# Row maxima by blocks of 128 keys in full chunks, with a changed projection and token order

## The chip, the cores and the metric

The program runs on one core of a Trainium2 chip. The core has TensorE (PE: matrix products into PSUM), VectorE (DVE), ScalarE (ACT), GpSimd (POOL), and SyncE (SP), which issues most DMAs; the engines run their own instruction streams and wait for each other by semaphores. The metric is the time of one execution on the device, in microseconds.

## The reference

Four sequences of 1,024 tokens with 128 features pass two layers. The first is causal attention with 16 heads of 8 features and a bias linear in the distance, then a gated feed-forward network with two more hidden layers; the second is a gated linear scan along the sequence, then a shared expert and one of eight routed experts for each token. A layer norm stands behind each of the four.

```python
qkv = x @ W_qkv.T
scores = einsum('bhqd,bhkd->bhqk', q, k) * scale - slopes * rel
scores = where(causal_mask, finfo.min, scores)
out = einsum('bhqk,bhkd->bhqd', softmax(scores), v)
x = layernorm(x + out @ W_o.T)
h = silu(x @ w1) * (x @ w2)
x = layernorm(x + gelu(gelu(h @ h1) @ h2) @ w3)
gate, val = sigmoid(x @ W_in[:D] + b), x @ W_in[D:] + b
state[t] = (1 - gate[t]) * state[t - 1] + gate[t] * tanh(val[t] @ W_s + b_s)
x = layernorm(x + x + state @ W_o + b_o)
y = shared(x) + expert[argmax(x @ Wg)](x)
x = layernorm(x + y)
```

## The kernel before

**Projection** (`project`). Eight pieces of 512 tokens; of each piece, q and k are made as 128 x 512 products in PSUM and split into three bf16 parts that add up to the float32 value. ScalarE copies the product out in full and its high part (lines 419 and 420), DVE subtracts the high part and casts the rest to the middle part (437, 439), POOL subtracts that for the low part (384). The parts go to DRAM and come back as rows, one DMA line for each head, with the constants of the distance bias and of the mask beside them.

**Attention** (`attend`). Sixteen iterations of four heads of one sequence. An iteration has 12 steps, one for each block of 128 keys against a half of 512 queries: four for the first half, eight for the second. A step is: scores of two heads in two halves of PE's rows (line 627), one chunk of maxima, scores of the other two heads, one more chunk, the product of the probabilities with the values of two steps before (644), the remaining chunks. ScalarE exponentiates two heads at a time (710); on the steps that cross the diagonal POOL sets what lies above it to zero (585). The exponent's shift is the row's maximum, and it has to be known before the first score, since two of the score product's 64 rows add it. So the maxima are found ahead: the *chunks* of a later iteration, products of a query block with up to 512 keys in a ring of three PSUM banks (606), with mask products of 64 columns added on the diagonal (612), are reduced by DVE to one column per head (732). There are 40 chunks an iteration, in the order of query blocks; an early query block has few keys, so its chunk takes two heads by 128 or 256 columns, or 384 columns of one; 3 or 4 chunks fall in each step.

The maxima of keys 512 and later stand in a second table and are joined with the first at step 3 (`join_max`, 738). PE then transposes the table (619, `turn_max`, step 5), DVE splits it into two bf16 parts (745, 747, `split_shift`), and SP writes them into the query rows of the next iteration with four DMAs (533, `store_shift`). PE waits for these at the head of each iteration (`shift_in`). SP also loads the rows of the iteration three ahead, in front of the shift. 66 chunks are made before the first iteration, 40 of it and 26 of the second. In the last two iterations DVE splits the weights of the later layers, whose raw loads SP issues behind the last shift.

**Token stage** (`token_layers`). Eight groups of 512 tokens pass the rest of the first layer, the scan and the router in a software pipeline; TOKEN_STEP lists the tasks of one turn of all engines by name, piece and the lag of the group. `hid1` and `hid2` are the two hidden layers' products, `mix` the attention output's projection, `scan_in`, `scan_mid` and `scan_out` the products in front of, within and behind the scan (1363), `turn1`, `turn2` transposes, `norm_mix` the pieces of a layer norm on DVE. `hidden_two` orders the products of `hid2`. The experts follow as a stage of their own.

## Time and profile before

| what | us |
|---|---|
| median of three runs | 1088.57 |
| lowest and highest | 1087.64, 1092.24 |
| the profiled execution | 1086.95 |
| its span, first to last instruction | 1085.2 |
| busy in the span: PE, DVE, ACT, POOL | 930.1, 823.7, 554.3, 313.2 |

The projection runs to about 45 us, the first iteration's first scores come at 82 us, the attention ends at 505, the token stage at 870; the experts fill the rest. Busy shares are means over these stages. A row's idle time is that of its engine just before it, and the name behind the arrow is what ended it. PE's clock is given as a share of 2.4 GHz: 1.00 is that level and 0.50 the 1.2 GHz level.

### The profile page before, as it was taken

To read this page: it belongs to the slowest core of one execution; us is meant where nothing else is said; L and a number is where in the kernel's file an instruction comes from. 1 tells how busy PE (TensorE), PEld (TensorE's weight loads), DVE (VectorE), ACT (ScalarE), POOL (GpSimd) and SP (SyncE) were. 2 spreads that over 40 slices of the span, in tenths; PEclk is the share of its full clock that TensorE was granted. 3 is DMA by queue.
4 is the path that set the end of the run, shared out by engine and by line. 5 is a ranking of instruction groups with operands and counts; after the bars stand their busy time and mean duration, and the time that the engine had idled before them with its cause. 6 is when DMAs were issued, how large, how long until landed. Compare 5 with 4: busy or idle time off the path is not lost. (4 is left out here: it accounts for less than half of the span.)

```text
span 1085.2 us, 21264 instructions
## 1 busy us (share of the span) xinstructions
PE 930.1 (86%) x6922; PEld 577.8 (53%) x6923; DVE 823.7 (76%) x2174; ACT 554.3 (51%) x861; POOL 313.2 (29%) x446
## 2 busy tenths in 40 slices
PE   6599999999999999985679988989899856689993
PEld 3333333333343333322457877878778745468882
DVE  5898999999999999967457878677787464367674
ACT  4306667767777777774444443434535411344441
POOL 5401222222222222242321523234232221232224
PEclk9658999999999999998799999999999986699997
DMA  4620000001011110044200000000000001312210
GB/s 162 224 74 19 32 32 32 32 32 33 33 35 36 33 33 22 3 135 170 83 1 10 31 1 30 1 29 29 1 20 1 20 20 58 128 43 66 63 44 29
DMA packets 30863, 51.08 MB, mean 47 GB/s; under 512 B 7576, under 2 KB 20376, under 8 KB 30384
## 3 DMA queue, kind: packets, MB, share of 16 engines
q1 hardware_dynamic: 27952, 43.04, 12.3%
q0 software_dynamic: 2816, 6.84, 1.8%
q8 instruction: 52, 0.85, 0.3%
q14 instruction: 43, 0.35, 0.1%
HBM read 34.36 MB, written 15.23 MB: 46 GB/s over the span
## 5 line engine op out<-in xcount | busy, mean ns | idle before, releaser
L710 ACT ACTIVATE probs<-ps_score 128x1024 f32<-128x1024 f32 (+3 forms) x384 | 289.9, 813 | 162.5 <-PE ps_score L627 161.4
L732 DVE TENSOR_REDUCE row_max<-ps_ring 128x1 f32<-128x512 f32 (+2 forms) x448 | 265.1, 643 | 29.3 <-PE ps_ring L606 16.9
L606 PE MATMUL ps_ring<-k_rows,q_rows 62*128 62x512 bf16 (+3 forms) x768 | 211.9, 349 | 24.8 <-DVE row_max L732 10.5
L585 POOL TENSOR_SCALAR_AFFINE_SELECT probs<-probs 128x256 f32<-128x256 f32 x256 | 106.5, 423 | 341.5 <-ACT probs L710 338.8
L606 PEld LDWEIGHTS ps_ring<-k_rows,q_rows 62*128 62x128 bf16 x768 | 64.5, 95 | 187.7 <-DVE row_max L732 109.0
L644 PE MATMUL ps_out<-probs,v_quad 128*16 128x512 f32 (+3 forms) x1536 | 162.7, 496 | 1.0 <-ACT out_rows L699 0.7
L627 PE MATMUL ps_score<-q_rows,k_rows 64*128 64x512 bf16 (+3 forms) x768 | 146.4, 331 | 9.0 <-ACT probs L710 8.4
L732 DVE TENSOR_REDUCE row_max_late<-ps_ring 128x2 f32<-128x256 f32 (+2 forms) x192 | 104.9, 594 | 4.5 <-PE ps_ring L612 2.8
L1101 PE MATMUL ps_pair<-x_t,upper_parts 128*128 128x512 f32 x288 | 95.8, 428 | 6.4 <-DVE x_t L1348 3.7
L612 PE MATMUL ps_ring<-mask 64*128 64x64 bf16 x1024 | 96.1, 196 | 0.0
L612 PEld LDWEIGHTS ps_ring<-mask 64*128 64x128 bf16 x1024 | 81.8, 100 | 26.2 <-issue 5.9
L1064 POOL TENSOR_TENSOR hid_a<-gated,hid_a 128x512 fp32r<-128x512 f32 x32 | 40.4, 1282 | 152.8 <-ACT hid_a L1235 152.8
L1101 PE MATMUL ps_hid<-hid_b,upper_parts 128*128 128x512 f32 x256 | 70.2, 427 | 1.3 <-ACT hid_b L1258 1.2
L627 PEld LDWEIGHTS ps_score<-q_rows,k_rows 64*128 64x128 bf16 x768 | 48.7, 93 | 39.6 <-ACT probs L710 28.5
L1101 PEld LDWEIGHTS ps_pair<-x_t,upper_parts 128*128 128x128 f32 x288 | 57.4, 205 | 22.8 <-DVE gated L1339 5.9
L1101 PE MATMUL ps_hid<-hid_a,upper_parts 128*128 128x512 f32 x256 | 66.2, 403 | 2.2 <-POOL hid_a L1064 1.5
L1246 ACT ACTIVATE x_t<-ps_turn 128x512 fp32r<-128x512 f32 x24 | 14.3, 598 | 94.9 <-PE ps_turn L1080 94.9
L1529 POOL DMA_INDIRECT out<-expert_normal,expert_out_ids x40 | 38.3, 958 | 78.8 <-DVE expert_normal L247 69.6
L1101 PEld LDWEIGHTS ps_hid<-hid_b,upper_parts 128*128 128x128 f32 x256 | 50.1, 201 | 17.3 <-ACT hid_b L1258 3.7
L1067 POOL TENSOR_TENSOR hid_b<-unsplit,hid_b 128x512 fp32r<-128x512 f32 x32 | 41.5, 1297 | 52.9 <-ACT hid_b L1258 52.7
L1621 ACT ACTIVATE expert_hid_t<-expert_ps_h 128x512 f32<-128x512 f32 x40 | 23.9, 598 | 63.7 <-PE expert_ps_h L1563 63.7
L1054 POOL DMA_INDIRECT slots<-group_slots,slot_at x32 | 31.2, 974 | 87.6 <-DVEq L1404 62.7
(184 smaller groups left out, 1566.4 us busy)
## 6 DMA issues: line engine op xcount, KB each, us to landing
qk_parts<-probs SPq DMA_DIRECT2D x8, 768.0 KB, 5.8
expert_rows<-slots SPq DMA_DIRECT2D x40, 128.5 KB, 2.1
sb_e<-in_e SPq DMA_DIRECT2D x2, 2048.0 KB, 10.6
q_rows<-qk_parts SPq DMA_DIRECT2D x32, 96.0 KB
k_rows<-qk_parts SPq DMA_DIRECT2D x32, 96.0 KB
q_rows<-qk_parts SPq DMA_DIRECT2D x32, 64.0 KB
k_rows<-qk_parts SPq DMA_DIRECT2D x32, 64.0 KB
x_g<-in_x SPq DMA_DIRECT2D x8, 256.0 KB, 3.3
```

The lines of the kernel that those rows point to most:

```text
L585: pool.affine_select(out=tile, in_=tile, compare_op=ALU.is_ge, fill=0.0, base=0, pattern=[[0, 2], [1, P]], channel_multiplier=-1).then_inc ...
L606: last = pe.matmul(out, q_rows[u][row(a, 0, MAX_ROWS), pair, qb * P:(qb + 1) * P], k_rows[u][row(a, 0, MAX_ROWS), pair, k0:k0 + nk], start ...
L612: last = pe.matmul(out[:, at:at + HALF], mask[row(a, 0, HALF), h, :], mask[row(a, 0, HALF), 2, 0:HALF], start=False, stop=h == 1)
L627: last = pe.matmul(ps_score[:, 2 * pair + a, span(s):GROUP], k_rows[u][row(a, 0, ROWS), pair, kb * P:(kb + 1) * P], q_rows[u][row(a, 0, RO ...
L644: last = pe.matmul(ps_out[32 * j:32 * j + VCOLS, span(s):GROUP], v_quad[u % 2][:, kb, j * VCOLS:(j + 1) * VCOLS], probs[:, s % (LAG + 1), ...
L710: act.activation(probs[:, s % (LAG + 1), 2 * pair:2 * pair + 2, span(s):GROUP], ps_score[:, 2 * pair:2 * pair + 2, span(s):GROUP], ACT.Exp ...
L732: dve.tensor_reduce(out, ps_ring[:, place[1], 0:len(heads) * nk].rearrange("p (m k) -> p m k", k=nk), axis=AX.X, op=ALU.max).then_inc(ring ...
L1054: pool.indirect_dma_start(n.slots[:, :], bass.IndirectOffsetOnAxis(slot_at[:, k:k + 1], 0), slots[:, k, :], None).then_inc(scattered, 16)
L1064: pool.tensor_tensor(hid_a[:, 1, m, :], gated[:, m % 2, :], hid_a[:, 0, m, :].bitcast(F32), ALU.subtract).then_inc(gated_split, 1)
L1067: pool.tensor_tensor(hid_b[:, 1, m, :], unsplit[:, m % 2, :], hid_b[:, 0, m, :].bitcast(F32), ALU.subtract).then_inc(hid_split, 1)
L1101: last = pe.matmul(out, (upper, lower)[weight][k][at], x[part], start=start and i == 0, stop=stop and i == len(parts) - 1)
L1529: pool.indirect_dma_start(n.out[:, :], bass.IndirectOffsetOnAxis(out_ids[:, k:k + 1], 0), normal[:, k, :], None).then_inc(scattered, 16)
```

## The change

The chunks are cut anew. The scores needed for the maxima are 36 blocks of 128 x 128 for each head, 144 an iteration; any four blocks of the same half of PE's rows make one chunk of 512 columns, so that there are 36 chunks, three in each step. Eight (kind D) hold the diagonal blocks of two query blocks of two heads; two of them, one for each half, are made together as a pair in steps 1, 3, 9 and 10, with mask products of four times 64 columns; they take two banks and are released one right after the other. The others (kind L) hold one or two spans of consecutive keys. DVE reduces every chunk to four block maxima in a table, and the join at step 6 reduces the table (8 columns for each query block and head) to the row maximum; transposition and split follow at step 8. 51 chunks stand ahead of the first iteration. The two heads of a score product are issued with the half first that the last chunk did not use. The weights are split in steps 9 to 11 of iteration 14 and 0, 1, 3, 4 of the last.

In the projection the loops are written out, ScalarE makes the middle part, DVE subtracts twice, the first time out of PSUM, and POOL takes no part. In the token stage `hid1` piece 1 and `scan_mid` stand earlier, `take` later, and `hidden_two` has another order.

```diff
...
+SPANS = [((1, 0, 1), (3, 0, 3)), ((2, 0, 2), (6, 4, 2)), ((4, 0, 4),), ((5, 0, 4),), ((5, 4, 1), (7, 4, 3)), ((6, 0, 4),), ((7, 0, 4),)]
...
+def max_chunks(pattern):
...
+    diagonal = iter([("D", a, x) for x in range(0, SEQ_TILES, 2) for a in range(2)])
+    plain = [iter([("L", j, k) for k in range(len(SPANS)) for j in (a, a + 2)]) for a in range(2)]
...
-MAX_JOIN, TURN_MAX = TURN_OUT[1] + 1, TURN_OUT[1] + 3
+MAX_JOIN, TURN_MAX = TURN_OUT[0], TURN_OUT[0] + 2
+STEP_PATTERN = ("LLL", "DDL", "LLL", "DDL", "LLL", "LLL", "LLL", "LLL", "LLL", "DDL", "DDL", "LLL")
+STEP_ORDER = [(MAX_JOIN + 1 + k) % NSTEPS for k in range(NSTEPS)]
+CHUNK_LIST = max_chunks("".join(STEP_PATTERN[s] for s in STEP_ORDER))
+NCHUNKS, RING_BANKS = len(CHUNK_LIST), 3
...
+class Chunk:
...
+            return table[:, at:at + 2, h:h + 5:4, DIAGONAL_COLUMNS[h]]
...
         def _(pool):
             ones = n.values[:, :, :].rearrange("p t (h c) -> p t h c", h=HEADS)[:, :, :, HDIM:VCOLS]
             pool.memset(ones, 1.0).then_inc(ones_set, 1)
...
-                    pool.tensor_tensor(low, rest[c][:, which, :], mid, ALU.subtract).then_inc(split, 1)
...
+                if t >= CHUNKS:
+                    pe.wait_ge(rested, 2 * (t - CHUNKS) + 2)
+                    pe.wait_ge(values_made, t - CHUNKS + 1)
...
-                    act.activation(full[c][:, which, :], ps[:, c, which, :], ACT.Copy, scale=scale)
...
+            def mid(t, u, c, which):
+                act.wait_ge(rested, 2 * t + which + 1)
+                act.activation(parts_of(u, c, which)[1], rest[c][:, which, :], ACT.Copy).then_inc(mid_made, 1)
+
+            for t, u, c in PIECES:
+                if c == 0 and t >= 2 * CHUNKS:
+                    act.wait_ge(parts_out[u], OUTS)
+                high(t, u, c, 0)
+                high(t, u, c, 1)
+                mid(t, u, c, 0)
...
-                    dve.tensor_tensor(left, full[c][:, which, :], high, ALU.subtract).then_inc(rested, 1)
...
-                    dve.tensor_copy(mid, left).then_inc(rested, 1)
...
+            def left(t, u, c, which):
+                dve.wait_ge(high_made, 2 * t + which + 1)
+                dve.scalar_tensor_tensor(rest[c][:, which, :], ps[:, c, which, :], SCALE[which], parts_of(u, c, which)[0],
+                                         ALU.mult, ALU.subtract).then_inc(rested, 1)
+
+            def low(t, u, c, which):
+                dve.wait_ge(mid_made, 2 * t + which + 1)
+                dve.tensor_tensor(parts_of(u, c, which)[2], rest[c][:, which, :], parts_of(u, c, which)[1],
+                                  ALU.subtract).then_inc(split, 1)
+
+            for t, u, c in PIECES:
+                left(t, u, c, 0)
+                if t:
+                    low(*PIECES[t - 1], 1)
+                left(t, u, c, 1)
+                low(t, u, c, 0)
+            low(*PIECES[-1], 1)
...
-        SPLIT_STEPS = [(ITERS - 2, TURN_MAX + 1 + k) for k in range(len(SPLIT_WEIGHTS) - 1)] + [(ITERS - 1, TURN_MAX)]
+        SPLIT_STEPS = [(ITERS - 2, s) for s in range(TURN_MAX + 1, NSTEPS)] + [(ITERS - 1, s) for s in (0, 1, 3, 4)]
...
+            def diagonal_products(i, u, r):
+
+                chunks = [Chunk(i, r + a) for a in range(2)]
+                banks = [take_bank("chunk", i, r + a) for a in range(2)]
+                for h in range(2):
+                    for chunk, bank in zip(chunks, banks):
+                        rows64 = row(chunk.half, 0, HALF)
+                        blocks = bank.rearrange("p (m k) -> p m k", k=P)[:, :, h * HALF:(h + 1) * HALF]
+                        pe.matmul(blocks, mask[rows64, h * P:(h + 1) * P], mask[rows64, 2 * P:2 * P + QUAD * HALF].rearrange("p (m k) -> p m k", k=HALF),
+                                  start=h == 0, stop=False)
+                for m in range(QUAD):
+                    for chunk, bank in zip(chunks, banks):
+                        j, qb, kb, _ = chunk.pieces[m]
+                        last = pe.matmul(bank[:, m * P:(m + 1) * P], q_rows[u][row(chunk.half, 0, MAX_ROWS), j // 2, qb * P:(qb + 1) * P],
+                                         k_rows[u][row(chunk.half, 0, MAX_ROWS), j // 2, kb * P:(kb + 1) * P], start=False, stop=m == QUAD - 1)
+                        if m == QUAD - 1:
+                            last.then_inc(max_scored, 1)
+                lane[0] = chunks[1].half
...
-                for a in range(2):
+                for a in (1 - lane[0], lane[0]):
...
+                    early = 2 if slots and Chunk(slots[0][0], slots[0][2]).kind == "D" else 1
...
+                chunk = Chunk(i, r)
+                dve.wait_ge(max_scored, chunk.made + 1)
+                bank = ps_ring[:, ring.bank["chunk", i, r], :].rearrange("p (x y k) -> p x y k", x=2, y=2)
+                dve.tensor_reduce(chunk.maxima(block_max[u % 2]), bank, axis=AX.X, op=ALU.max).then_inc(ring_read, 1)
+
...
+            def join_max(i, u):
+
+                dve.wait_ge(ring_read, ring.place["chunk", i, NCHUNKS - 1] + 1)
...
-                dve.tensor_tensor(late, late, top2[u % 2][:, :, :], ALU.max).then_inc(max_joined, 1)
+                blocks = block_max[u % 2][:, :, :, :].rearrange("p j (o h) c -> p j o h c", o=2)
+                dve.tensor_reduce(top[u % 2][:, :, :].rearrange("p j (h o) -> p j o h", o=2), blocks, axis=AX.X, op=ALU.max).then_inc(max_joined, 1)
...
+            for table in block_max:
+                dve.memset(table[:, :, :, :], LOWEST).then_inc(tables_set, 1)
...
+    ("rank", 0, -2), ("scatter", 0, -2), ("down_s", 0, -2), ("hid1", 1, 0), ("turn2", 0, -1), ("mix", 0, 1),
+    ("norm_mix", 0, 1), ("norm_mix", 1, 1), ("norm_mix", 2, 1), ("scan_in", 0, -1), ("hid1", 2, 0), ("scan_mid", 0, -1),
...
+                places = [(0, 0, range(HT - 1)), (0, 1, range(HT - 1)), (1, 0, range(HT - 1)), (0, 0, (HT - 1,)),
+                          (1, 0, (HT - 1,)), (1, 1, range(HT - 1)), (0, 1, (HT - 1,)), (1, 1, (HT - 1,))]
...
```

TensorE in the first iteration, steps 8 and 9: `ps_score` are scores, `ps_ring` chunks, `ps_out` the product with the values. Before:

```order
L606 MATMUL ps_ring<-k_rows,q_rows 128x512
L627 MATMUL ps_score<-q_rows,k_rows 128x384 x2
L606 MATMUL ps_ring<-k_rows,q_rows 128x128
L612 MATMUL ps_ring<-mask 128x64 x2
L606 MATMUL ps_ring<-k_rows,q_rows 128x128
L612 MATMUL ps_ring<-mask 128x64 x2
```

and after:

```order
L650 MATMUL ps_ring<-eye,row_max 32x128
L658 MATMUL ps_score<-q_rows,k_rows 128x384 x2
L627 MATMUL ps_ring<-mask 128x4x64 x4
L632 MATMUL ps_ring<-k_rows,q_rows 128x128 x8
L658 MATMUL ps_score<-q_rows,k_rows 128x384 x2
L613 MATMUL ps_ring<-k_rows,q_rows 128x256 x2
```

Before, a diagonal chunk of two heads by 128 columns had mask products of its own and stood as a single chunk between the scores; now one run of four masks and eight 128-column products, two banks, stands between the two pairs of scores, and the transposition of the maxima has moved in ahead of them.

VectorE around the join and the shift, first iteration; `row_max` is the table that is transposed, `shift` its split. Before:

```order
L759 TENSOR_TENSOR attn<-ps_ring,inverse 128x4x32
L732 TENSOR_REDUCE row_max_late<-ps_ring 128x1 x4
L738 TENSOR_TENSOR row_max<-row_max,row_max_late 128x4x4
L732 TENSOR_REDUCE row_max<-ps_ring 128x2 x4
L732 TENSOR_REDUCE row_max<-ps_ring 128x1 x2
L745 TENSOR_SCALAR shift<-ps_ring 32x128
L747 SCALAR_TENSOR_TENSOR shift<-ps_ring,shift 32x128
```

and after:

```order
L758 TENSOR_REDUCE block_max<-ps_ring 128x4 x12
L766 TENSOR_REDUCE row_max<-block_max 128x4x2x4
L783 RECIPROCAL inverse<-ps_ring 128x16
L787 TENSOR_TENSOR attn<-ps_ring,inverse 128x4x32
L758 TENSOR_REDUCE block_max<-ps_ring 128x4 x4
L758 TENSOR_REDUCE block_max<-ps_ring 128x2x2 x2
L773 TENSOR_SCALAR shift<-ps_ring 32x128
L775 SCALAR_TENSOR_TENSOR shift<-ps_ring,shift 32x128
```

Between join and shift there were six chunks and there are now one output (`inverse`, `attn`) and six chunks; join and shift stand three steps later, and all chunks are alike.

TensorE in the token stage, one group's turn in the steady loop; `ps_hid` with `hid_a` is `hid1`, with `hid_b` `hid2`, `ps_turn` with `x` `turn2`, `ps_tok` with `attn_t` `mix` and with `state` `scan_out`, `ps_pair` with `x_t` `scan_in` and with `val` `scan_mid`. Before:

```order
L1080 MATMUL ps_turn<-sb_eye,x 128x128 x4
L1087 MATMUL ps_tok<-sb_wo_t,attn_t 128x128 x4
L1101 MATMUL ps_hid<-hid_a,upper_parts 128x512 x8
L1101 MATMUL ps_pair<-x_t,upper_parts 128x512
L1101 MATMUL ps_pair<-x_t,lower_parts 128x512
L1101 MATMUL ps_pair<-x_t,upper_parts 128x512 x2
L1101 MATMUL ps_pair<-x_t,lower_parts 128x512
L1101 MATMUL ps_pair<-x_t,upper_parts 128x512
L1101 MATMUL ps_hid<-hid_a,upper_parts 128x512 x16
L1185 MATMUL ps_pair<-val,sb_ws_t 128x512
L1101 MATMUL ps_hid<-hid_b,upper_parts 128x512 x16
L1087 MATMUL ps_tok<-sb_wo_t,state 128x128 x4
```

and after:

```order
L1111 MATMUL ps_turn<-sb_eye,x 128x128 x4
L1118 MATMUL ps_tok<-sb_wo_t,attn_t 128x128 x4
L1132 MATMUL ps_pair<-x_t,upper_parts 128x512
L1132 MATMUL ps_pair<-x_t,lower_parts 128x512
L1132 MATMUL ps_pair<-x_t,upper_parts 128x512 x2
L1132 MATMUL ps_pair<-x_t,lower_parts 128x512
L1132 MATMUL ps_pair<-x_t,upper_parts 128x512
L1132 MATMUL ps_hid<-hid_a,upper_parts 128x512 x8
L1216 MATMUL ps_pair<-val,sb_ws_t 128x512
L1132 MATMUL ps_hid<-hid_a,upper_parts 128x512 x8
L1132 MATMUL ps_hid<-hid_b,upper_parts 128x512 x16
L1118 MATMUL ps_tok<-sb_wo_t,state 128x128 x4
```

Eight products of `hid1` (`hid_a`) have left the place between `mix` and `scan_in` and now stand ahead of the turn; of the sixteen that stood ahead of `scan_mid`, eight now stand behind it, between it and `scan_out`.

## Rows read from the trace of the kernel before

**Rows 1.** Busy us by stretch: length, PE, PEld, DVE, ACT, POOL, clock, DMA, GB/s.
```profile
60.00:80.00 20.00, 18.29 (x99) 7.79 (x98) 19.20 (x38) 0.00 (x0) 0.00 (x0) 0.50 0.22 77
110.00:440.00 330.00, 314.38 (x3317) 129.41 (x3314) 302.11 (x588) 234.53 (x325) 88.16 (x215) 1.00 0.10 32
```

**Rows 2.** Line 738, 110 to 440 us: count, min/median/max ns, first, last start.
```profile
L738 DVE TENSOR_TENSOR row_max<-row_max,row_max_late x13: 174/175/177, 121.3 to 438.9; 128x16 f32<-128x16 f32 x13
```

**Rows 3.** VectorE by form: count | busy us, mean ns | idle us before.
```profile
L732 DVE TENSOR_REDUCE row_max<-ps_ring 128x1 f32<-128x512 f32 x320 | 202.0, 682 | 28.0 <-PE ps_ring L606 16.9 <-PE ps_ring L612 9.5
...
L732 DVE TENSOR_REDUCE row_max_late<-ps_ring 128x1 f32<-128x384 f32 x64 | 31.2, 549 | 2.3 <-PE ps_ring L612 2.3
...
L732 DVE TENSOR_REDUCE row_max_late<-ps_ring 128x2 f32<-128x256 f32 x32 | 12.1, 419 | 0.0
...
L759 DVE TENSOR_TENSOR attn<-ps_ring,inverse 128x128 f32<-128x128 f32 x32 | 9.3, 291 | 1.1
...
L755 DVE RECIPROCAL inverse<-ps_ring 128x16 f32<-128x16 f32 x32 | 7.9, 247 | 2.7 <-PE ps_ring L653 2.7
```

**Rows 4.** VectorE's timeline before the first iteration: start, length of a run, us.
```profile
54.94 0.74 DVE L732 TENSOR_REDUCE row_max_late<-ps_ring 128x2 f32<-128x256 f32 x2
...
55.72 2.48 DVE L732 TENSOR_REDUCE row_max<-ps_ring 128x1 f32<-128x512 f32 x4
...
61.71 1.94 DVE L732 TENSOR_REDUCE row_max_late<-ps_ring 128x1 f32<-128x384 f32 x4
```

**Rows 5.** VectorE's timeline inside an iteration; idle us before in brackets.
```profile
257.04 1.00 DVE L732 TENSOR_REDUCE row_max<-ps_ring 128x1 f32<-128x384 f32 x2
...
258.72 1.29 DVE L732 TENSOR_REDUCE row_max<-ps_ring 128x1 f32<-128x512 f32 x2 [0.68 <-PE ps_ring L612]
...
264.41 0.75 DVE L732 TENSOR_REDUCE row_max_late<-ps_ring 128x2 f32<-128x256 f32 x2
...
266.04 2.48 DVE L732 TENSOR_REDUCE row_max<-ps_ring 128x1 f32<-128x512 f32 x4 [0.88 <-PE ps_ring L606]
```

**Rows 6.** SyncE's shift DMAs, line 533: ns to issue, us to landing.
```profile
L533 SPq DMA_DIRECT2D q_rows<-shift x64: 503/589/1648, 69.7 to 469.7; - x64
...
DMA to landing us min/median/max: 1.7/1.7/8.4
```

**Rows 7.** Projection: VectorE by line and form.
```profile
L439 DVE CAST probs<-k_rows 128x512 bf16<-128x512 f32 x8 | 10.1, 1262 | 0.3
...
L439 DVE CAST probs<-q_rows 128x512 bf16<-128x512 f32 x8 | 8.4, 1054 | 0.3
...
L437 DVE TENSOR_TENSOR q_rows<-q_rows,probs 128x512 f32<-128x512 f32 x8 | 5.5, 683 | 13.3 <-ACT probs L420 13.3
```

**Rows 8.** Projection: GpSimd's subtraction by line and form.
```profile
L384 POOL TENSOR_TENSOR probs<-q_rows,probs 128x512 bf16<-128x512 f32 x8 | 12.3, 1534 | 12.4 <-DVE probs L439 12.4
```

**Rows 9.** Projection: ScalarE by line and form.
```profile
L420 ACT ACTIVATE probs<-ps_qkv 128x512 bf16<-128x512 f32 x16 | 10.1, 632 | 0.0
...
L419 ACT ACT_TABLE_LOAD x2 | 2.6, 1283 | 12.8 <-PE ps_qkv L397 7.8 <-DMA qk_parts<-probs 5.1
```

**Rows 10.** VectorE's timeline at the first split weight.
```profile
474.11 0.43 DVE L773 CAST upper_parts<-q_rows 128x512 fp32r<-128x512 f32 x1 [6.21 <-DMA q_rows<-in_w_t]
```

**Rows 11.** Token stage: the scan, line 1363, and who waited (us, times).
```profile
L1363 DVE TENSOR_TENSOR_SCAN state<-kept,val x4: 1224/1224/1224, 582.5 to 850.7; 128x512 f32<-128x512 f32 x4
...
  PE ps_tok L1087: 15.4, 7
```

**Rows 12.** Token stage: TensorE's timeline in one group.
```profile
659.44 1.16 PE L1087 MATMUL ps_tok<-sb_wo_t,attn_t 128*128 128x128 f32 x8 [0.75 <-DVE group_slots L1399]
...
663.68 3.85 PE L1101 MATMUL ps_hid<-hid_a,upper_parts 128*128 128x512 f32 x16
...
674.40 1.95 PE L1087 MATMUL ps_tok<-sb_wo_t,state 128*128 128x128 f32 x8 [2.20 <-DVE state L1363]
...
676.85 4.39 PE L1101 MATMUL ps_hid<-hid_b,upper_parts 128*128 128x512 f32 x16
```

More of the change, by code:

```diff
@@ new lines, in __init__ @@
+        for i in range(ITERS):
+            for s in range(NSTEPS):
+                late, chunks = chunks_of(s)
+                ahead = 1 if late else 2
+                if i + ahead < ITERS:
+                    uses += [("chunk", i + ahead, r) for r in chunks]
+                if s == TURN_OUT[1] and i:
+                    uses.append(("out", i - 1, 1))
+                if s == TURN_OUT[0]:
+                    uses.append(("out", i, 0))
+                if s == TURN_MAX and i + 1 < ITERS:
+                    uses.append(("turn", i + 1, 0))
@@ L330, in project @@
         wqkv = sb("wqkv", [P, 3, P], F32)
[L332 removed]
+        rest = [rows.spare(c, 1).rearrange("p (w n) -> p w n", w=2) for c in range(CHUNKS)]
         part = rows.part
@@ new lines, in span_products @@
+            def span_products(i, u, r):
+                chunk, first = Chunk(i, r), 0
+                bank = take_bank("chunk", i, r)
+                for j, qb, kb, count in chunk.pieces:
+                    last = pe.matmul(bank[:, first:first + count * P], q_rows[u][row(chunk.half, 0, MAX_ROWS), j // 2, qb * P:(qb + 1) * P],
+                                     k_rows[u][row(chunk.half, 0, MAX_ROWS), j // 2, kb * P:(kb + count) * P], start=True, stop=True)
+                    first += count * P
+                last.then_inc(max_scored, 1)
+                lane[0] = chunk.half
```

286 lines of the change are left out of this document (112 added, 174 removed).

## The prediction

> **What bounds the kernel now.** I read the page first, then the busy time by stretch, the instructions of VectorE (DVE) by form, its timeline over one attention iteration, the chain, and last the rows of each edited place. The chain that ended last names only lines of the experts, the last stage, so it says nothing about the places that change, and the stages have to be read one by one. In the projection's last third and the attention's first maxima the reader should see DVE at 19.20 of 20 us with TensorE's clock granted at 0.50, the 1.2 GHz level; in the attention body DVE at 302 and PE at 314 of 330 us, so two engines run almost full and take turns to wait, while ScalarE with its exponentials has 235 of 330 and is no bound [rows 1].
>
> One instruction a body iteration, the join of the two maxima tables, gives the period: (438.9 − 121.3) / 12 = 26.47 us [rows 2]. Against it stands DVE's own work. Its reductions overlap at their ends, so I take the spacing and not the duration: four of 512 columns run 2.48 us and the last lasts .682, so (2.48 − .68) / 3 = .60 each; of 384 columns (1.94 − .55) / 3 = .46; of two heads by 128 columns .74 − .42 = .33 [rows 3, 4]. Before: 24 + 4 chunks at .60, 8 at .46 and 4 at .33 = 21.8 us; two outputs and the shift are three pairs of small instructions of some .5 each (.25 + .29 less the overlapped ends), the join adds .1: 23.4. So DVE stands idle 3.1 us in each period, and the timeline of one iteration shows where: .68 and .88 us, each right behind a run of the short chunks (two of 384 columns, two of 2 x 128), the rest in some nine small waits [rows 5]. All waits are for PE: a short chunk is reduced in .33 to .46 us, while the scores and products that PE has to put between two chunks take as long as ever.
>
> **The chunks.** Columns stay as they are: 24·512 + 4·512 + 8·384 + 4·256 = 18,432 = 36·512, and so do PE's score columns and mask columns (64 of 64 against 16 of 256). DVE after: 36 at .60 = 21.6, outputs and shift 1.5, the new join .33 (256 columns: the spacing of the 2 x 128 chunks; no row reads such a table from SBUF, so .2 to .7 with the .68 of a 512-column reduction as the upper end) = 23.4. **DVE's work is unchanged; only its idle time can go.** Each step now has three chunks of .60 against PE's step, and the short runs are gone, so I take off the two waits named (.68 + .88 = 1.56, call it 1.6) and leave the other 1.5: 24.9 a period. Bounds per iteration: 0 (the waits move to the diagonal pairs) and 3.1 (none left). For 14 full iterations −22 (0 to −43). PE has 314.38 / 330 busy, about 1.3 us a period free [rows 1]; its ends are modelled, so that does not forbid 1.6, but it speaks against 3.1.
>
> A diagonal pair takes two of three banks and hands both over together; one bank, .60 us, is left as DVE's cover. At the full clock I cost that at nothing: the pair needs twice the columns of two plain chunks, and each short chunk of before already came with its masks. Without the cover it costs one .88 wait per pair, four a period, 3.5. Order of halves inside the scores: no row, between 0 and the small waits; taken as 0.
>
> The join moves from step 3 to 6 and the shift from 5 to 8, past the first output. The two instructions cost what they did, but SP's four DMAs now start with three steps of chunks left instead of six. One issue takes .59 us and a transfer 1.7 in the middle, 8.4 at most [rows 6]: 3 × .59 until the last issue starts and 1.7, so about 3.5 us from the split to the last landing. PE reaches its wait for them nine chunks on, three ahead of DVE, so 6 × .60 = 3.6 us after the split, and DVE then still has three full banks, 1.8 us. Taken as 0; it is the late-side rival below. What is behind that wait on PE is everything: scores, products, chunks.
>
> **Before the first iteration.** Early chunks fall from 26 to 15: on DVE 14.0 us (4 at .33, 4 at .46, 18 at .60) against 9.0, −5.0; the work comes back in the last iterations. Against it six diagonal pairs stand at half clock, where PE's part doubles [rows 1]; each may leave DVE from no wait to one like the .88 of the body, .5 taken, +3. Taken −2 (−5 to +2). Two memsets of 256 columns now stand ahead of DVE's first chunk, while the rows for it are still on the way from DRAM; uncovered they would cost two such spacings, .7.
>
> **Projection.** DVE per 512-column piece before: 5.5 twice for the subtraction of q and k and 8.4 + 10.1 for the cast, over 8 pieces: 3.7 us [rows 7]. The casts run at 1.05 and 1.26 while POOL subtracts in 1.53 [rows 7, 8]. After: two subtractions out of PSUM and two in SBUF, at .68 each, 2.7; ScalarE two high parts, two middles and the values at .63, 3.2 [rows 7, 9], which is now the longer. (3.7 − 3.2)·8 = −4; and of two table loads of 1.28 one goes [rows 9]: −5 in all (0, if the input loads set it, to 8·(3.7 − 2.7) + 1.3 = −9). No stall is added: PE's banks come free on DVE's subtraction and the values copy, both ahead of the old third copy.
>
> **Tail.** Before, DVE waited 6.21 us for the last iterations' raw weights [rows 10]. The shift that SP queues ahead of those loads is 3 steps later, and seven more chunks fall in the last-but-one iteration (21 instead of 14, 7 × .60 = 4.2); against it the splits are now spread over the next, beside work that leaves DVE free. Half of the 4.2 is taken, +2 (−2 to +6, where nothing of the 4.2 is hidden and the weights come late as well).
>
> **Token stage.** PE waits for the scan's state 15.4 us in 7 groups, 2.20 each [rows 11]; the clock halves there, seen in eight state products of 1.95 us against 1.16 for eight such with another input, and in sixteen 512-column ones of 4.39 against 3.85 [rows 12]. The middle part of the scan moves ahead of three normalization pieces and eight of the second kind of products, and hid1's second pass ahead of the turn, where PE waited .75 [rows 12]. Gross 2.20 + .79 + .54 = 3.5 a group; the new neighbours (scan input right behind the mixing, the turn behind the last normalization) can wait as that .75 does, 0 to 1.5, taken 1.0. Net 2.5 × 7 = −18 (0 to −25). The reversed order inside the second hidden layer: its sixteen products start here without a wait [rows 12], taken 0. Experts: unchanged, 0.
>
> **Sum.** −5 −2 −22 +2 −18 = −45 against the profiled 1086.95: 1042. The runs' median is 1088.57, 1.6 above the profiled one, so 1043.
>
> A rule beside it. The spacing of the reductions has a fixed part: .60 for 512 columns less .46 for 384 leaves .14 for 128, so .60 − 4 × .14 = .04 that does not grow with the columns, and by the chunks of 2 x 128 .33 − 2 × .14 = .05 [rows 4, 5]. The Trainium skill, VectorE: DVE Perf Modes, in its section on the TRN2 errata, has a fixed 120 cycles, 125 ns, for each VectorE instruction that reads PSUM, and advises few large ones. Four reductions fewer an iteration save .5 us by the rule and .2 by the rows, which are in the 23.4 above; by the rule the sum would be some 4 us lower (an estimate from that page). The same table charges ScalarE 52 cycles more where it reads SBUF than where it reads PSUM, which speaks against moving the middles there: 16 of them would then cost .7 us more (an estimate). No row has such a copy.
>
> **Rivals.**
> - A, the waits move: DVE's idle 3.1 stays, because the diagonal pairs open a gap for each one closed. For: two banks of three at once. Against: it needs .88 at four places. 1043 + 22 = 1065.
> - B, the token waits only move, the scan's chain (scan of 1.22 us, products, turn [rows 11]) being as long as ever. 1043 + 18 = 1061. A and B together: 1083.
> - C, DVE without idle, 23.4 a period: 1.5 × 14 = 21 more off, 1022. Against: PE's 1.3 us.
> - D, slower: PE's wait at the iteration's head for the shift. If transfers land as the slowest does, 8.4 us, the split-to-landing time is 1.8 + 8.4 = 10.2, less 3.6 and 1.8 of cover, plus .6 until the next chunk: 5.4 × 14 = 76, 1043 + 76 = 1119. It decides from 45 / 14 = 3.2 us an iteration, landing 8 us behind the split. For: SP loads the rows of a later iteration, which are traffic in the same stretch, and the rows' largest 8.4. Against: median 1.7.
>
> **How the numbers follow.** Likeliest .45, range of its own 1030 to 1056; A .19, B .12, C .10, A and B .07, D .07. Range 1012 to 1080: it holds the first four and their bounds, and leaves A-and-B and D out. 0.5% is 5.4 us, about what the measurement can tell; A and B lies at its edge, counted as no change. Faster .86, same .07, slower .07.
>
> **What the profile after would show.** Joins 24.9 us apart; no DVE wait of over .5 us but before diagonal pairs; no PE wait for the shift's DMA; projection end some 5 us earlier; PE's wait on the state under 1 us and eight state products near 1.2. A join period at 26 or above, or a PE wait for the shift in each iteration, makes the prediction wrong.

## The result

| | median us | ratio to before, 95% interval |
|---|---|---|
| before (6 runs) | 1090.40 | |
| changed (6 runs) | 1081.16 | 0.9911 [0.9889, 0.9934] |

The change is faster, by 0.9%. The prediction said 1043 with a range of 1012 to 1080: the sign came out, the size did not, and the time lies just above the range. The profiled execution of the changed kernel is the shortest of its six runs, 1077.04 us, and the one with the highest mean granted clock (.932; the others .924 to .930). Its span is 1075.3 us against 1085.2.

Where the 9.9 us of span went, between marks in both traces: the start of VectorE's first reduction, of the first scores, of iteration 14, the end of the last scores, the start of the first expert product:

| stretch | before | changed | difference | forecast |
|---|---|---|---|---|
| start to the first chunk (projection) | 46.35 | 44.06 | −2.3 | −5 |
| to the first score (first maxima) | 36.0 | 34.5 | −1.5 | −2 |
| to iteration 14 (the body) | 373.1 | 364.9 | −8.2 | −22 |
| to the last score (tail) | 45.2 | 45.7 | +0.5 | +2 |
| to the first expert product (token stage) | 429.1 | 430.6 | +1.5 | −18 |
| experts | 155.4 | 155.5 | 0 | 0 |

**The body.** The new join's row in the same window, then the busy row and VectorE's reductions, which answer to [rows 1 to 3]:

```profile
L766 DVE TENSOR_REDUCE row_max<-block_max x13: 420/420/420, 121.3 to 432.3; 128x32 f32<-128x256 f32 x13
110.00:440.00 330.00, 307.78 (x3066) 110.87 (x3065) 304.68 (x549) 243.14 (x331) 88.09 (x213) 1.00 0.09 31
L758 DVE TENSOR_REDUCE block_max<-ps_ring 128x4 f32<-128x512 f32 x458 | 283.1, 682 | 23.4 <-PE ps_ring L632 12.0 <-PE ps_ring L613 11.3
```

(432.3 − 121.3) / 12 = 25.92 us from one join to the next (the *period*) against 26.47: .55 a period, not 1.6. Half of VectorE's idle time in front of reductions now ends with line 632, the products of a diagonal pair; a plain chunk has none of these. One iteration of VectorE's timeline, to be set beside [rows 5]:

```profile
250.13 0.69 DVE L758 TENSOR_REDUCE block_max<-ps_ring 128x4 f32<-128x512 f32 x1 [0.58 <-PE ps_ring L613]
250.85 0.42 DVE L766 TENSOR_REDUCE row_max<-block_max 128x32 f32<-128x256 f32 x1
...
255.04 0.69 DVE L758 TENSOR_REDUCE block_max<-ps_ring 128x4 f32<-128x512 f32 x1 [0.29 <-PE ps_ring L613]
...
256.52 1.89 DVE L758 TENSOR_REDUCE block_max<-ps_ring 128x4 f32<-128x512 f32 x3 [0.29 <-PE ps_ring L632]
258.59 5.47 DVE L758 TENSOR_REDUCE block_max<-ps_ring 128x4 f32<-128x512 f32 x9 [0.19 <-PE ps_ring L632]
264.25 3.77 DVE L758 TENSOR_REDUCE block_max<-ps_ring 128x4 f32<-128x512 f32 x6 [0.19 <-PE ps_ring L632]
...
268.80 6.67 DVE L758 TENSOR_REDUCE block_max<-ps_ring 128x4 f32<-128x512 f32 x11 [0.29 <-PE ps_ring L632]
```

The waits of .68 and .88 are gone. In their place stand one at each of the four pairs, .19 to .29, and two in the *full steps*, 4 to 8, whose exponentials have the most columns: .58 ahead of the join and .29 ahead of the shift. Each costs .08 more than its idle time says, as the reduction in front of it no longer overlaps the one behind: spacing .87 instead of .60 at a pair. TensorE's timeline shows the other side of a pair:

```profile
255.88 0.39 PE L627 MATMUL ps_ring<-mask 64*128 64x256 bf16 x4 [0.39 <-DVE block_max L758]
256.10 0.40 PE L632 MATMUL ps_ring<-k_rows,q_rows 62*128 62x128 bf16 x8
...
263.61 0.39 PE L627 MATMUL ps_ring<-mask 64*128 64x256 bf16 x4 [0.46 <-DVE block_max L758]
```

TensorE waits for VectorE to empty the second bank, and VectorE, with one bank of .60 left, then waits for TensorE: the two stand in turn. These are the pairs of steps 9 and 1; at the other two TensorE's wait is .13 us or less. The time that counts is the same at all four: from the end of the reduction that frees the second bank to the first reduction of the pair it is .78 us (255.73 to 256.52 and 268.02 to 268.80 in the rows above; at the two waits of .19, .60 of cover and .19). The cover is one reduction, .60, at two pairs, and the two short instructions of the shift or of the output, .49, at the other two.

**The shift.** TensorE's wait at the iteration's head, rival D, is absent: the transfers landed in 4.9 us at most, and a score product waited once, .6 us.

```profile
L543 SPq DMA_DIRECT2D q_rows<-shift x64: 503/589/1741, 70.0 to 465.1; - x64
...
  PE ps_score L658: 0.6, 1
...
DMA to landing us min/median/max: 1.7/1.8/4.9
```

**The token stage.** The wait on the scan's state [rows 11] is gone in the steady groups. TensorE's waits there (who waits, for what, us, times, longest), 572 to 838 us:

```profile
PE ps_pair L1132 <- DVE x_t L1379: 9.0, 8, 2.2
PE ps_pair L1216 <- DVE val L1383: 8.1, 5, 2.1
PE ps_turn L1111 <- DVE x L260: 2.5, 4, 1.3
```

19.6 us now stand earlier in the same chain, against 12.4 on the state before (582 to 851 us): the scan's input waits for the turned x, its middle product for val. All of TensorE's idle time there, summed over its lines, is 22.7 us against 20.3. Scans of every second group start (838.0 − 572.2) / 6 = 44.3 us a group apart, against 44.7, so the stage is a little shorter although more is waited: the granted clock is .99 of full in this execution and was .97 before, and as many matmuls took 243 us instead of 249 (rows in the last section).

**The projection.** VectorE ends its part at 38.4 us instead of 42.2, 3.8 earlier, the largest part of the 5 forecast. ScalarE waits twice for the parts' transfers before it may write the buffer again (once, 5.1 us, before). Behind the projection 1.5 us of the 3.8 are lost, as the first reduction waits for TensorE, which waits for its rows from DRAM. The other kernels below that have the new projection start their first chunk between 42.8 and 44.3 us, so the gain is 2.1 to 3.6 us.

```profile
23.12 1.08 ACT L412 ACTIVATE probs<-ps_qkv 128x512 bf16<-128x512 f32 x2 [2.14 <-DMA qk_parts<-probs]
31.43 1.09 ACT L412 ACTIVATE probs<-ps_qkv 128x512 bf16<-128x512 f32 x2 [2.05 <-DMA qk_parts<-probs]
```
```profile
44.06 3.68 DVE L758 TENSOR_REDUCE block_max<-ps_ring 128x4 f32<-128x512 f32 x6 [1.92 <-PE ps_ring L613]
```

### The profile page after: what moved, and what is told of

Its sections match the earlier page's. It is cut to its first block and busy times, and to the rows that moved or that the text cites. A ratio compares the mean times of both kernels' runs of the same rounds, so it can differ in the third digit from the quotient of the medians.

```text
span 1075.3 us, 20356 instructions
## 1 busy us (share of the span) xinstructions
PE 901.2 (84%) x6538; PEld 541.0 (50%) x6539; DVE 815.1 (76%) x2112; ACT 559.0 (52%) x860; POOL 289.1 (27%) x430
## 5 line engine op out<-in xcount | busy, mean ns | idle before, releaser
L758 DVE TENSOR_REDUCE block_max<-ps_ring 128x4 f32<-128x512 f32 x576 | 355.8, 682 | 33.4 <-PE ps_ring L632 17.5
L613 PE MATMUL ps_ring<-k_rows,q_rows 62*128 62x512 bf16 (+3 forms) x640 | 164.5, 332 | 14.1 <-DMA k_rows<-in_key_rows 11.7
L658 PE MATMUL ps_score<-q_rows,k_rows 64*128 64x512 bf16 (+3 forms) x768 | 138.7, 333 | 16.5 <-ACT probs L742 13.8
L613 PEld LDWEIGHTS ps_ring<-k_rows,q_rows 62*128 62x128 bf16 x640 | 52.4, 96 | 120.9 <-DVE block_max L758 86.2
L658 PEld LDWEIGHTS ps_score<-q_rows,k_rows 64*128 64x128 bf16 x768 | 39.1, 93 | 98.7 <-ACT probs L742 86.6
L1132 PE MATMUL ps_hid<-hid_b,upper_parts 128*128 128x512 f32 x256 | 64.1, 398 | 0.2
L1560 POOL DMA_INDIRECT out<-expert_normal,expert_out_ids x40 | 38.4, 961 | 78.8 <-DVE expert_normal L260 69.6
L1289 ACT ACTIVATE unsplit<-ps_hid,sb_sh 128x512 f32<-128x512 f32 x32 | 22.0, 688 | 70.5 <-PE ps_hid L1132 70.5
L1132 PEld LDWEIGHTS ps_hid<-hid_a,upper_parts 128*128 128x128 f32 x256 | 48.0, 191 | 17.4 <-issue 3.4
L1688 DVE TENSOR_TENSOR expert_hid<-expert_ps_z,expert_gelu 128x512 f32<-128x512 f32 x40 | 27.7, 691 | 36.2 <-PE expert_ps_z L1585 27.0
L675 PEld LDWEIGHTS ps_out<-probs,v_quad 128*16 128x16 f32 x1536 | 25.7, 94 | 51.8 <-issue 43.1
```

The source lines that it names most:

```text
L613: last = pe.matmul(bank[:, first:first + count * P], q_rows[u][row(chunk.half, 0, MAX_ROWS), j // 2, qb * P:(qb + 1) * P], k_rows[u][row(c ...
L658: last = pe.matmul(ps_score[:, 2 * pair + a, span(s):GROUP], k_rows[u][row(a, 0, ROWS), pair, kb * P:(kb + 1) * P], q_rows[u][row(a, 0, RO ...
L675: last = pe.matmul(ps_out[32 * j:32 * j + VCOLS, span(s):GROUP], v_quad[u % 2][:, kb, j * VCOLS:(j + 1) * VCOLS], probs[:, s % (LAG + 1), ...
L758: dve.tensor_reduce(chunk.maxima(block_max[u % 2]), bank, axis=AX.X, op=ALU.max).then_inc(ring_read, 1)
L1132: last = pe.matmul(out, (upper, lower)[weight][k][at], x[part], start=start and i == 0, stop=stop and i == len(parts) - 1)
L1560: pool.indirect_dma_start(n.out[:, :], bass.IndirectOffsetOnAxis(out_ids[:, k:k + 1], 0), normal[:, k, :], None).then_inc(scattered, 16)
```

## The experiments

All stand on the changed kernel, for which the ratio is 0.9911 [0.9889, 0.9934]; ratios are to the kernel before, whose runs shared the chip. The period is the spacing of the joins in the steady iterations of one profiled execution. Where the intervals of two ratios overlap, the argument rests on the periods and waits, not on the totals.

### The diagonal pairs

*One by one*: one chunk after the other, each taking its own bank:

```diff
-                banks = [take_bank("chunk", i, r + a) for a in range(2)]
+                for chunk, a in zip(chunks, range(2)):
+                    bank = take_bank("chunk", i, r + a)
...
```

> The two chunks of a diagonal pair are made one after the other, each taking its own bank, so that the halves do not alternate inside them. Theory 'a pair needs two empty banks at once': VectorE's waits of .19 to .29 us at the four pairs of an iteration go, and the join's period falls from 25.92 to between 24.6 and 25.5 us, less what TensorE pays for eight masks and sixteen products that no longer run beside the other half (up to .43 us a pair). Rival 'TensorE has no time left in these steps': the period rises by .5 us or more, over 26.4.

Measured: period 25.60, 1077.16 us, 0.9890 [0.9850, 0.9931]. The two-bank theory's range ends at 25.5, so the size is between the two: three of the four waits are gone (one of .33 stays, in step 10). That TensorE pays here for products that no longer run beside the other half is argued from the next run, in which they do. The rival's 26.4 is excluded.

*Skewed*, so that the halves still alternate; the scores in front of a pair then end with the half that its first chunk does not use:

```diff
-                banks = [take_bank("chunk", i, r + a) for a in range(2)]
...
+                bank = take_bank("chunk", i, r)
+                for _ in masks(0, bank):
+                    pass
+                bank2 = take_bank("chunk", i, r + 1)
+                first, second = products(0, bank), masks(1, bank2)
+                for _ in second:
+                    next(first)
+                    next(first)
...
+                for _ in products(1, bank2):
+                    pass
```

> The pair is skewed: masks of the first chunk beside the last score of the other half, then the first chunk's products alternate with the second chunk's masks, then the second chunk's products; each bank is taken only when its own first product is due. Theory 'a pair needs two empty banks at once': TensorE's work stays the same, VectorE's four waits at the pairs go (about 1.3 us an iteration with the lost overlap), the period falls from 25.92 to 24.6 (to 25.2 if half of it moves to steps 5 to 8), the whole to between 1063 and 1071. Rival 'TensorE full': the waits move to the other steps and the period stays within .2 us of 25.9.

Measured: period 25.46, 1073.03 us, 0.9874 [0.9848, 0.9900].

```profile
L783 DVE TENSOR_REDUCE row_max<-block_max x13: 420/420/420, 116.4 to 422.6; 128x32 f32<-128x256 f32 x13
```

Thirteen joins in the same window; the last two spacings are 25.65 and 25.89, the ten before them 25.46. Its timeline:

```profile
247.91 0.69 DVE L775 TENSOR_REDUCE block_max<-ps_ring 128x4 f32<-128x512 f32 x1 [0.29 <-PE ps_ring L613]
...
249.10 1.89 DVE L775 TENSOR_REDUCE block_max<-ps_ring 128x4 f32<-128x512 f32 x3
251.22 9.29 DVE L775 TENSOR_REDUCE block_max<-ps_ring 128x4 f32<-128x512 f32 x15 [0.23 <-PE ps_ring L633]
...
268.46 0.69 DVE L775 TENSOR_REDUCE block_max<-ps_ring 128x4 f32<-128x512 f32 x1 [0.63 <-PE ps_ring L613]
```

Fifteen reductions now run in one stretch that the pair of step 1 had split. Of 1.3 us at the pairs .46 came off the period: the pair of step 10 still waits, .23, and the rest has moved to small waits elsewhere, ahead of the output of step 2 and of the join (.63 for .58) among them. The two-bank theory holds in its place and fails in its price. Both runs undo two things at once, that a pair needs two banks before it begins and that it hands over its first chunk only with its second; how much each costs is not shown.

### The place of the join, and the full steps

```diff
-MAX_JOIN, TURN_MAX = TURN_OUT[0], TURN_OUT[0] + 2
+MAX_JOIN, TURN_MAX = TURN_OUT[1] + 1, TURN_OUT[1] + 3
```

(The weights are split in the same steps as before this edit.)

> The join goes back to step 3 and the turn and the shift's split to step 5, with the new chunks; 24 early chunks instead of 15. Theory 'the shift's transfer is hidden in both places': the period stays within .15 us of 25.92 and the whole within 4 us. Rival 'the late shift costs at the head of an iteration': the period falls by .3 us or more.

Measured: period 25.64 (−.28), 1074.89 us, 0.9885 [0.9854, 0.9915]. The theory's .15 is passed and the rival's .3 not quite reached. The cause cannot be the rival's, as no wait for the transfer was there to lose; what changed is that join, turn and split left steps 6 to 8. Nine more early chunks bring the first score 4.3 us later (82.9 against 78.6), and the last iterations have fewer; at the end of the last score 2.5 us are won (486.7 against 489.2).

With the skewed pairs:

> The skewed pairs, with join at step 3 and turn and split at step 5, as before the change. With plain pairs this place gave a period of 25.64 instead of 25.92. Theory 'join, turn and split cost because they stand in the full steps beside the output's turn': the period falls from 25.46 by .2 to .4 us. Rival 'the gain came only from where the pairs fell in the ring': it stays within .1 us of 25.46.

Measured: 25.21 (−.25), 1068.53 us, 0.9818 [0.9765, 0.9871]. As the first theory said; the period tells it, as the intervals of the totals overlap.

Which engine holds the waits of the full steps? On the skewed kernel, first chunks are moved, and then one engine's work at a time is cut short:

```diff
+STEP_PATTERN = ("LLL", "DD", "LLL", "DDL", "LLLL", "LLLL", "LLL", "LLL", "LLL", "DDL", "DDL", "LL")
```

> The skewed pairs, and chunks moved: four in each of steps 4 and 5, two in steps 1 and 11, three elsewhere. Theory 'ScalarE gates steps 4 to 8': a full step takes ScalarE two exponentials of 1,024 columns, .97 us each, 1.94 against VectorE's 1.79 for three chunks, and .61 for the copy of the output in step 5, so VectorE has some 1.3 us to spare there and none elsewhere; two more chunks there take up the wait of .72 us before the join and most of the .37 before the shift, and the period falls from 25.46 by .6 to 1.2 us. Rival 'VectorE waits for TensorE's own work there': two more chunks make these steps longer by as much as the others get shorter, the period stays within .3 us of 25.46 or rises.

Measured: period 25.58 (+.12), 1077.56 us, 0.9914 [0.9880, 0.9947]. The wait ahead of the join went and one of .76 appeared ahead of the output of step 2. The period is the rival's, the wait that went the first theory's: the run does not decide between the engines.

> The skewed kernel with the exponential done on only half of the 512 query columns in steps 5 to 8 (so the other half's probabilities are stale; part of the computation is left out). ScalarE has .43 us less per instruction, 3.4 us an iteration; TensorE and VectorE do what they did. Theory 'ScalarE gates steps 4 to 8': the waits of .37 and .72 us there go and the period falls from 25.46 to 24.4 or less. Rival 'TensorE's own work gates them': the period stays within .2 us.

> The skewed kernel with the product of probabilities and values on only half of the 512 query columns for steps 5 to 7 (the sums of the other half are incomplete; part of the computation is left out). TensorE has .43 to .5 us less in each of steps 7, 8 and 9, 1.3 to 1.5 us an iteration; ScalarE and VectorE do what they did. Theory 'ScalarE gates steps 4 to 8': the period falls by less than .3 us. Rival 'TensorE's own work gates them': the waits of .37 and .32 us around the shift go, and the period falls by .5 us or more.

```diff
+                        end = GROUP // 2 if 5 <= s <= 8 else GROUP
...
+                    end = GROUP // 2 if 5 <= s <= 7 else GROUP
```

Measured: 24.60 (−.86) with the short exponential, not quite its theory's 24.4; 24.90 (−.56) with the short product, the rival's .5. One run each; both leave out a part of the computation. VectorE ahead of join and shift, first with the short exponential, then with the short product:

```profile
258.03 7.57 DVE L776 TENSOR_REDUCE block_max<-ps_ring 128x4 f32<-128x512 f32 x12
265.64 0.42 DVE L784 TENSOR_REDUCE row_max<-block_max 128x32 f32<-128x256 f32 x1
...
266.46 3.75 DVE L776 TENSOR_REDUCE block_max<-ps_ring 128x4 f32<-128x512 f32 x6
270.14 0.27 DVE L791 TENSOR_SCALAR shift<-ps_ring 32x128 bf16<-32x128 f32 x1
```
```profile
248.73 11.23 DVE L776 TENSOR_REDUCE block_max<-ps_ring 128x4 f32<-128x512 f32 x18
...
267.90 0.69 DVE L776 TENSOR_REDUCE block_max<-ps_ring 128x4 f32<-128x512 f32 x1 [0.63 <-PE ps_ring L613]
268.63 0.42 DVE L784 TENSOR_REDUCE row_max<-block_max 128x32 f32<-128x256 f32 x1
```

Less ScalarE work takes away both waits; less TensorE work leaves the one ahead of the join (.63) and takes the one ahead of the shift and that of the pair behind it. So the shift's wait belongs to both engines. For the join's the short product is no test, since it saves TensorE work in steps 7 to 9, behind the join. There the traces speak for ScalarE. In the changed kernel its instructions of steps 4 to 6 follow each other without an idle row, the copy of the output among them, from 244.32 to 250.42: 6.1 us, while VectorE's nine chunks take 5.4.

```profile
244.32 3.77 ACT L742 ACTIVATE probs<-ps_score 128x1024 f32<-128x1024 f32 x4 [0.97 <-PE ps_score L658]
247.95 0.63 ACT L731 ACTIVATE out_rows<-ps_out 128x512 f32<-128x512 f32 x1
248.43 1.99 ACT L742 ACTIVATE probs<-ps_score 128x1024 f32<-128x1024 f32 x2
251.10 3.89 ACT L742 ACTIVATE probs<-ps_score 128x1024 f32<-128x1024 f32 x4 [0.69 <-PE ps_score L658]
```

And TensorE's matmuls wait in the body for only two things, the bank of a pair and an exponential, the latter twice an iteration, .31 each, in the steps ahead of the join (who waits, for what, us, times, longest, 110 to 440 us):

```profile
PE ps_ring L627 <- DVE block_max L758: 10.6, 25, 0.5
PE ps_score L658 <- ACT probs L742: 8.1, 26, 0.3
```

VectorE's rows name TensorE each time, because the chunk stands behind a score that waits for an exponential in TensorE's order.

### The token stage

The old order in the changed kernel (the lines of TOKEN_STEP and of `places` in the diff, taken back):

> The changed kernel with the token order and the order inside the second hidden layer of before. Theory 'the token waits only moved': TensorE's wait on the scan's state comes back (about 2.2 us in each of 7 groups), the waits on the scan's input and on val go, and scans of every second group stand 44.7 us a group apart instead of 44.3; the whole is 0 to 3 us longer than the changed kernel, within 0.3%. Rival 'the new order gains as forecast and something later in the token stage or the experts eats it': 10 us or more longer.

Measured: 1079.59 us, 0.9934 [0.9908, 0.9960], beside 0.9911 for the changed one: neither longer nor shorter by what the runs can tell. TensorE waits on the state again (12.1 us in 6), not on val. The waits had only moved.

In the changed kernel, one move undone, `hid1` piece 1 behind `norm_mix` 2 again (the run with skewed pairs below came before it):

```diff
-    ("rank", 0, -2), ("scatter", 0, -2), ("down_s", 0, -2), ("hid1", 1, 0), ("turn2", 0, -1), ("mix", 0, 1),
-    ("norm_mix", 0, 1), ("norm_mix", 1, 1), ("norm_mix", 2, 1), ("scan_in", 0, -1), ...
+    ("rank", 0, -2), ("scatter", 0, -2), ("down_s", 0, -2), ("turn2", 0, -1), ("mix", 0, 1),
+    ("norm_mix", 0, 1), ("norm_mix", 1, 1), ("norm_mix", 2, 1), ("hid1", 1, 0), ("scan_in", 0, -1), ...
```

> The changed kernel with one move undone: the second piece of the first hidden layer stands again between the mixing and the scan's input. Theory 'that piece was the cover of the scan's input and of val': TensorE's waits on x_t (9.0 us in 8) and val (8.1 in 5) go, the whole gets 5 to 10 us shorter than the changed kernel, 1071 to 1076. Rival 'the stage's length is set by other waits and the clock': within 3 us of it.

Measured: 1070.77 us, 0.9838 [0.9808, 0.9868], some 8 us by the ratios under the changed kernel. TensorE's waits, 572 to 838 us:

```profile
PE ps_turn L1111 <- DVE x L260: 7.1, 6, 1.3
PE ps_pair L1132 <- DVE gated L1370: 3.1, 6, 0.8
PE ps_tok L1118 <- DVE group_slots L1430: 1.7, 5, 0.3
PE ps_pair L1132 <- DVE x_t L1379: 0.2, 1, 0.2
```

Both x_t and val are gone and the state has not come back; what is new is the turn's wait on the last normalization piece, which `scan_mid` now stands in front of. With skewed pairs:

> The skewed pairs, and the second piece of the first hidden layer goes back between the mixing and the scan's input; the scan's middle product stays early. Theory 'each wait of the chain is a lack of cover': TensorE's waits on the scan's input (9.0 us in 8) and on the turn (2.5) go, the one on val (8.1 us in 5) stays and the one on the state stays away; the token stage gets 5 to 10 us shorter than in the skewed kernel as far as the clock does not fall elsewhere. Rival 'the waits only move': the state's wait of 1 to 2 us in each group comes back and the stage keeps its length within 3 us.

Measured: 1064.23 us, 0.9790 [0.9741, 0.9838]; x_t .2, val none, the turn 7.3. The gain is the theory's, its account only half: val's wait, which was to stay, went, and the turn's, which was to go, grew.

Another cover, also with skewed pairs: the old order with `hid2` piece 2 ahead of `scan_out`:

```diff
-    ("hid2", 0, 0), ("hid2", 1, 0), ("scan_out", 0, -1), ...
+    ("hid2", 0, 0), ("hid2", 1, 0), ("hid2", 2, 0), ("scan_out", 0, -1), ...
```

> The skewed pairs with the token order of before, in which the third piece of the second hidden layer moves ahead of the scan's output product. Theory 'lack of cover': eight more products of .23 us, 1.9 us, stand in the wait of 2.20 us on the state, which falls to .3 or less, and no other wait grows by more than .7 us, since what follows the scan's output on TensorE keeps one piece of cover; the token stage gets 8 to 14 us shorter than with the order of before. Rival 'the waits only move': a wait of about 2 us appears behind the scan's output, at the next turn or at the first products of the next group, and the stage keeps its length within 3 us.

Measured: 1075.58 us, 0.9890 [0.9832, 0.9947]: the rival. The state's wait went and 12.9 us on x_t came, at the next group's first products.

### The projection

The whole of `project` as before, with its count in `wait_parts`:

> The changed kernel with the projection of before. Theory 'VectorE ends the projection 3.75 us earlier, but the first chunk waits for its rows from DRAM': the first chunk starts 2 to 3 us later than with the new projection, and the whole is longer by as much. Rival 'the projection gives the forecast 5 us, lost again in the first maxima': the first chunk 4 us or more later.

Measured: first chunk at 46.37 us instead of 44.06, as the first theory said (up to 3.6 later than in the other kernels with the new projection, still short of the rival's 4); 1081.60 us, 0.9934 [0.9911, 0.9957], too near the changed kernel's to tell apart.

### A faster version

Skewed pairs, join at step 3, `hid1` piece 1 back; and then the turn moved:

```diff
-    ("turn1", 0, 1), ("norm_scan", 3, -1), ...
-    ("hid2", 2, 0), ("hid2", 3, 0),
+    ("hid2", 2, 0), ("turn1", 0, 1), ("norm_scan", 3, -1), ...
+    ("hid2", 3, 0),
```

> Skewed pairs, join at step 3, and the second piece of the first hidden layer back between the mixing and the scan's input. Theory 'the gains stand in separate stages and add': attention period 25.21, token waits as in the kernel with that piece back, the whole 4 to 5 us under its 1064, 1058 to 1062. Rival 'the token stage's length depends on where its waits fall against the clock': the attention gains but the whole stays at 1064 or above.

> As the kernel with join at 3 and that piece back, and the turn behind the scan's output moves behind the third piece of the second hidden layer. Theory 'lack of cover': TensorE's wait of 1.2 us on the last normalization piece (7.3 us in 6) goes, another 5 us or so off, 1052 to 1058. Rival 'the wait moves': the first gate products of the next group wait for the turned x by as much, no change within 2 us.

Measured: 1059.95 us, 0.9739 [0.9709, 0.9769], and 1060.55 us, 0.9758 [0.9739, 0.9777]. The first is 2.6% under the kernel before and 1.7% under the changed one; its gain over the 1064 without the earlier join is at the edge of what the runs tell. Moving the turn again only moved its wait: 8.7 us on x_t in 6 for 7.3 on the turn.

## Why the prediction missed, step by step

- **Projection (−5, was −2.3).** ScalarE's 3.2 us a piece, on which the sum rests, was sized well: its pieces start 3.07 apart (14.75 to 17.82 us). VectorE's 2.7 took four durations of .68 where .60 apart is what they run, without harm to the sum. "0, if the input loads set it" named the wrong transfer: the waits in the rows are for the parts' way out and the rows' way in.
- **First maxima (−2, was −1.5)** and **tail (+2, was +.5)**: within their bounds. Of the first the mechanism came out too: at a granted clock of .50 from 44 to 78 us each of the six pairs costs VectorE .6, where .5 was taken. (The row of 60 to 80 us, which the prediction reads for the projection's last third as well, lies wholly in the first maxima.)

```profile
48.34 1.89 DVE L758 TENSOR_REDUCE block_max<-ps_ring 128x4 f32<-128x512 f32 x3 [0.60 <-PE ps_ring L632]
50.82 5.47 DVE L758 TENSOR_REDUCE block_max<-ps_ring 128x4 f32<-128x512 f32 x9 [0.60 <-PE ps_ring L632]
```

- **Diagonal pairs ("at the full clock I cost that at nothing").** This step failed. I compared the pair's columns with those of two chunks, not the time between the release of the second bank and the first reduction, .78 us, with the cover of .60 or less. Four pairs have .19 to .29 of idle time and .08 of lost overlap each, 1.3 us an iteration, between my 0 and the 3.5 without cover.
- **"I take off the two waits named and leave the other 1.5."** The two named waits did go. The remainder did not stay as it was: against the sign of no wait above .5 us but at the pairs, waits of .58 and .29 in the full steps and the four at the pairs took its place, 25.9 − 23.4 = 2.5 us in all instead of 1.5; VectorE's own 23.4 came out as forecast. The full steps are held by ScalarE and, around the shift, by TensorE too (short exponential −.86, short product −.56), while I had put ScalarE aside by its mean, 235 of 330 us [rows 1]. Join and shift moved into these steps, which I had costed at nothing: .25 to .28. Rival A describes the body better than the forecast: most of the idle time moved.
- **Token stage ("the new neighbours can wait, 0 to 1.5, taken 1.0").** This step failed, and the bound with it: the new waits are 19.6 us in six groups, 3.3 each, where the state's had been 12.4. The piece moved ahead of the turn was the cover of x_t and, through it, of val; I had booked its move as a gain against a wait of .75 [rows 12]. Undone alone it gives some 8 us. The signs named for this stage held, the state's wait is gone from the steady groups and eight state products take 1.06 us, and still nothing was won: they show that one wait left, not that none came. Rival B is what happened; A and B together, 1083 in the prediction and given .07, came nearest to the 1081.
- **The shift's wait (rival D)** did not appear, by the cover worked out.
- **The rule beside the sum.** Nine equal reductions in 5.47 us with the last at .69 are .60 apart, the spacing of before, so the rows' fixed part of .04 to .05 stands. The Trainium skill's 120 cycles for a read out of PSUM (VectorE: DVE Perf Modes, section on the TRN2 errata) would put them .66 apart, (120 + 512) / .96 GHz, an estimate; the measured spacing decides. The advice of large instructions, which the prediction ties to it, is given there for reads out of SBUF. ScalarE's copies took .63 us out of SBUF (line 416) and .60 out of PSUM (line 412). The same table of the Trainium skill prices those out of SBUF 52 cycles above those out of PSUM, .04 us (an estimate), and these rows agree; they are single rows, and copies out of PSUM in the kernel before took .59 to .72, so they are no proof:

```profile
7.29 0.60 ACT L412 ACTIVATE probs<-ps_qkv 128x512 bf16<-128x512 f32 x1 [5.22 <-PE ps_qkv L400]
...
16.08 0.63 ACT L416 ACTIVATE probs<-q_rows 128x512 bf16<-128x512 f32 x1 [0.27 <-DVE q_rows L436]
```

## What to carry to other kernels

When two engines hand buffers to each other at nearly full load, price a burst by buffers: the time from the release of the last buffer it needs to the first hand-over, against the work left in the others. A mean busy share clears no engine: ScalarE at .7 held the steps where all its work is long. In a chain between engines, count the independent work beside each link before moving a piece; what looks like a free move takes the cover from another link.

## What was not expected of the hardware

The token stage's length with the same order differs from one profiled execution to the next. Scans stand 44.3 us a group apart in the changed kernel, and (831.5 − 560.3) / 6 = 45.2 in the skewed one, with the same waits of 9.0 and 9.1 on x_t; in the eight kernels above that keep its token order it is 44.8 to 45.6. The granted clock is .99 of full in the one and .97 in the other over the stage, as it was in the kernel before (the column before the DMA share; changed, skewed, before):

```profile
572.00:838.00 266.00, 243.23 (x1359) 201.86 (x1358) 208.72 (x666) 123.30 (x199) 87.99 (x77) 0.99 0.05 17
560.00:832.00 272.00, 250.69 (x1363) 206.83 (x1361) 203.96 (x666) 124.33 (x200) 87.91 (x77) 0.97 0.05 16
582.00:851.00 269.00, 248.68 (x1358) 207.17 (x1357) 203.40 (x653) 122.54 (x198) 87.18 (x76) 0.97 0.05 16
```

So the 44.3 of the changed kernel, and with it the +1.5 of the table, come from an execution with a high clock: at the clock of .97 the new order takes .5 us a group or more above the 44.7 of before (44.5 in the changed kernel with the old order), so it has made the stage a little longer, if anything. The totals are too coarse to show it. Why the clock fell at a wait in one execution and not in another stays open.
